# Layer norm, turned x tiles and the weights of heads 0 and 1 in the opening of an eight-core transformer layer: another order

**Profiler page.** How to read it: one execution, slowest core, us unless ns; L and a number is a source line. 1 busy time by engine, 2 the same in 40 slices (tenths; PEclk the granted TensorE clock), 3 DMA queues, 4 the chain that set the end, 5 groups by cost and what they waited for, 6 DMA issues and landing times.

```text
span 4364.1 us, 57364 instructions; the slowest of 8 cores (4335.7 to 4364.1 us)
## 1 busy us (share of the span) xinstructions
PE 4116.5 (94%) x19634; PEld 1894.7 (43%) x19634; DVE 1153.2 (26%) x2021; ACT 939.0 (22%) x1702; POOL 121.1 (3%) x232
## 2 busy tenths in 40 slices
PE   3689989899878999999999999999999999999999
PEld 1244444444433444444444444444444444444444
DVE  3346656566654111111111111111110000000000
ACT  2235555555554111111111111111110000000000
POOL 0000000000000000000000000000000000000000
PEclk9899999999999999999999999999999999999999
DMA  6142242322222434433443443444336776667763
GB/s 167 58 80 54 50 85 66 71 66 58 60 53 67 113 82 105 96 92 90 105 89 92 95 105 83 99 96 88 93 93 206 248 231 208 224 198 248 231 189 115
DMA packets 237299, 507.34 MB, mean 116 GB/s; under 512 B 18912, under 2 KB 101088, under 8 KB 232160
## 3 DMA queue, kind: packets, MB, share of 16 engines
q0 software_dynamic: 31040, 134.23, 17.5%
q1 hardware_dynamic: 118944, 201.66, 13.9%
q10 hardware_dynamic: 87040, 167.79, 12.3%
HBM read 545.56 MB, written 100.66 MB: 148 GB/s over the span
## 4 chain that ended last, share of the span: by engine, by line
PE 83%; issue 5%; ACT 4%; DVE 4%; DMA 3%; ACTq 0%; DVEq 0%; SPq 0%; POOL 0%; POOLq 0%
PE pb L734 25%; PE pb L703 20%; PE pb L714 20%; PE pb L522 5%; PE pb L545 4%; ACT at L1037 2%; DMA w<-wkq 2%; PE pb L620 2%; PE pb L603 1%; PE pb L690 1%; PE pb L724 1%; DMA xt<-x 1%; PE pb L504 1%; DVE ln_stats L794 1%; DMA whi<-wkq 1%
## 5 line engine op out<-in xcount | busy, mean ns | idle before, releaser
L734 PE MATMUL pb<-wring,u_sl 128*128 128x512 bf16 x5120 | 1107.2, 379 | 3.2 <-DVE foldst L952 3.2
L703 PE MATMUL pb<-xnT,w1sl 128*128 128x512 bf16 x4096 | 927.3, 379 | 0.0
L714 PE MATMUL pb<-xnT,w3sl 128*128 128x512 bf16 x4096 | 925.8, 379 | 0.0
L734 PEld LDWEIGHTS pb<-wring,u_sl 128*128 128x128 bf16 x5120 | 501.3, 98 | 609.0 <-issue 6.5
L703 PEld LDWEIGHTS pb<-xnT,w1sl 128*128 128x128 bf16 x4096 | 401.0, 98 | 483.6 <-issue 1.4
L714 PEld LDWEIGHTS pb<-xnT,w3sl 128*128 128x128 bf16 x4096 | 400.8, 98 | 483.3
L948 DVE TENSOR_TENSOR hidst<-silust,pb 128x512 bf16<-128x512 f32 x256 | 176.1, 688 | 1546.9 <-ACT silust L1086 1544.3
L522 PE MATMUL pb<-xnT,whi 128*128 128x512 bf16 x2048 | 526.9, 387 | 2.8 <-ACT xnT L982 2.8
L1090 ACT ACTIVATE ust<-pb 128x512 bf16<-128x512 f32 x256 | 152.9, 597 | 1602.1 <-PE pb L690 1602.1
L1037 ACT ACTIVATE at<-pb,rstdk 128x512 bf16<-128x512 f32 (+3 forms) x640 | 385.4, 619 | 200.7 <-PE pb L603 171.6
L880 DVE TENSOR_TENSOR acc<-acc,at 128x512 f32<-128x512 f32 (+3 forms) x512 | 304.9, 595 | 211.2 <-ACT at L1037 162.8
(11 more groups left out here) (79 smaller groups left out, 1558.3 us busy)
## 6 DMA issues: line engine op xcount, KB each, us to landing
wring<-wcat ACTq DMA_DIRECT2D x320, 512.0 KB, 5.2
w<-wkq SPq DMA_DIRECT2D x64, 512.0 KB, 4.0
w1sl<-w POOLq DMA_DIRECT2D x64, 512.0 KB, 5.7
w3sl<-w POOLq DMA_DIRECT2D x64, 512.0 KB, 8.0
w2f<-w2p POOLq DMA_DIRECT2D x64, 512.0 KB, 10.0
u_scr<-ust SPq DMA_DIRECT2D x256, 128.0 KB, 3.2
wcat<-foldst SPq DMA_DIRECT2D x128, 256.0 KB, 3.7
u_sl<-u_scr SPq DMA_DIRECT2D x32, 1024.0 KB, 7.7
```

Of the source, the lines that this page charges most:

```text
L703: mm = pe.matmul(ps_g[cb][:], w1sl[bb][:, dc * 128:(dc + 1) * 128], xnT[:, dc * T + tc * 512: dc * T + tc * 512 + 512], start=(dc == 0), s ...
L714: mm = pe.matmul(ps_u3[cb][:], w3sl[bb][:, dc * 128:(dc + 1) * 128], xnT[:, dc * T + tc * 512: dc * T + tc * 512 + 512], start=(dc == 0), ...
L734: return pe.matmul(ps_d[i][:], u_sl[:, kb * 512 + ttl * 128: kb * 512 + ttl * 128 + 128], wring[n % NWR][:, (kb % 2) * 1024 + dd5 * 512: ( ...
```

**Starting point.**

| | before |
|---|---|
| median of 3 runs | 4367.66 us (lowest 4366.67 us) |
| profiled execution, its own time | 4365.62 us |
| span of its slowest core | 4364.1 us (eight cores: 4335.7 to 4364.1) |
| TensorE busy | 4116.5 us, 94% of the span |
| VectorE, ScalarE, GpSimd busy | 1153.2, 939.0, 121.1 us |
| DMA moved | 507.34 MB, mean 116 GB/s |

**Task.**

```python
xn = layernorm(x)                                  # over 2048 features
q, k, v = xn @ Wq.T, xn @ Wk.T, xn @ Wv.T          # 16 heads of 128
q = layernorm(q * gamma + beta) * 128 ** -0.5      # k likewise, without the factor
attn = tril(einsum('bqhd,bkhd->bhqk', q, k) ** 2)
o = einsum('bhqk,bkhd->bqhd', attn, v) / (attn.sum(-1) + eps)
attention = o @ Wo.T
hidden = fwht(silu(xn @ W1.T) * (xn @ W3.T))       # Hadamard transform over 8192
out = x + attention + hidden @ W2.T
```

**Patch.** The list LEAD now holds single groups of four turns (T, 68 of them: four for the low part of tile 0, which are groups 4 to 7, and four for every tile) and quarters of a projection (P and V, four matmuls each). From the second quarter of tokens on, groups of turns stand after two of every three such pieces. ScalarE's rstd of tile j + 2 stands behind the copy of tile j's last group. The loads of whi of heads 0 and 1 by GpSimd are dropped: ScalarE casts them from w32, as the first half of L. GpSimd's load of the first value slab waits for the third x tile, and the last x tiles are loaded ahead of head 1's f32 weights.

```diff
+LEAD = [("T", 0), ("T", 1), ("T", 2), ("T", 3), ("L", 0), ("L", 1), ("T", 4), ("T", 5), ("T", 6), ("T", 7),
+        ("L", 2), ("L", 3)]
+LEAD += [("T", n) for n in range(8, 20)] + [("R", 0)]
+_turns = list(range(20, 4 * NTT + 4))
 for _tc in range(NTC):
+    _work = [("P", 8 * _tc + k) for k in range(8)] + [("V", 16 * _tc + k) for k in range(16)]
+    for _k, _w in enumerate(_work):
+        LEAD.append(_w)
+        if _k % 3 and _turns:
+            LEAD.append(("T", _turns.pop(0)))
+        if _k == 6:
+            LEAD.append(("C", 2 * _tc))
+        if _k == 10:
+            LEAD.append(("C", 2 * _tc + 1))
+        if _k == 15 and _tc == 0:
+            LEAD.append(("F", 0))
+        if _tc == 3 and _k in (3, 8, 13, 18):
+            LEAD.append(("L", 4 + _k // 5))
+        if _k == 17 and _tc == 3:
+            LEAD.append(("S", 0))
...
+    def turn(n):
+        return (0, n // 4, n % 4) if n < 8 else ((n - 4) // 4, 0, n % 4)
+    def wait_heads(eng, h):
+        if h < 2:
+            eng.wait_ge(w_cast, 4 * h + 4)
+        else:
+            eng.wait_ge(w_in[h % 2], 16 * (h // 2))
...
-        for j in range(4, 14):
+        for j in range(4, NTT):
             sp_x(sp, j)
         sp_w32(sp, 4)
         sp_w32(sp, 5)
-        for j in range(14, NTT):
-            sp_x(sp, j)
...
     def pool_program(pool):
-        pool_heads(pool, 0)
+        pool.wait_ge(xt_in[2], 16)
         pool_values(pool, 0)
-        pool_heads(pool, 1)
         pool_values(pool, 1)
...
             elif what == "P":
-                for dc in range(NDC):
-                    pe_project(pe, n, dc)
+                for dc in range(n % 4 * 4, n % 4 * 4 + 4):
+                    pe_project(pe, n // 4, dc)
             elif what == "V":
-                for dc in range(NDC):
-                    pe_value(pe, n, dc)
+                for dc in range(n % 4 * 4, n % 4 * 4 + 4):
+                    pe_value(pe, n // 4, dc)
...
     def dve_low(dve, n):
-        dve.wait_ge(w_in[h % 2], 16 * (h // 2 + 1))
+        if h < 2:
+            dve.wait_ge(w_cast, n + 1)
+        else:
+            wait_heads(dve, h)
...
     def dve_lead(dve):
             if what == "T":
-                if n + 1 < NTT:
-                    dve_norm(dve, n + 1)
-                if n + 2 < NTT:
-                    dve_stats(dve, n + 2)
+                j, lo, dq = turn(n)
+                if dq == 0 and not lo and j + 1 < NTT:
+                    dve_norm(dve, j + 1)
+                    if j + 2 < NTT:
+                        dve_stats(dve, j + 2)
...
+    def act_cast(act, n):
+        h, q = divmod(n, 4)
+        act.wait_ge(w32_in[n % 2], 16 * (n // 2 + 1))
+        act.activation(whi[h][:, q * 1024:(q + 1) * 1024], w32[n % 2][:], AF.Copy).then_inc(w_cast, 1)
...
     def act_lead(act):
             if what == "T":
-                if n + 2 < NTT:
-                    act_rstd(act, n + 2)
+                j, lo, dq = turn(n)
                 act_turned(act, n)
-            elif what == "P":
-                act_project(act, n)
+                if dq == 3 and not lo and j + 2 < NTT:
+                    act_rstd(act, j + 2)
+            elif what == "L":
+                act_cast(act, n)
+            elif what == "P" and n % 4 == 3:
+                act_project(act, n // 4)
```

More of the change, by code:

```diff
@@ L144, in stats_before @@
     return 1 + sum(1 for s in KEY_STATS if s <= step)
-LEAD = [("T", 0), ("L", 0), ("L", 1), ("T", 1), ("L", 2), ("L", 3), ("T", 2), ("T", 3), ("R", 0)]
+LEAD = [("T", 0), ("T", 1), ("T", 2), ("T", 3), ("L", 0), ("L", 1), ("T", 4), ("T", 5), ("T", 6), ("T", 7),
+        ("L", 2), ("L", 3)]
+LEAD += [("T", n) for n in range(8, 20)] + [("R", 0)]
+_turns = list(range(20, 4 * NTT + 4))
 for _tc in range(NTC):
[L152 to L160, removed]
+    _work = [("P", 8 * _tc + k) for k in range(8)] + [("V", 16 * _tc + k) for k in range(16)]
[13 more added lines that the diff above has]
+            LEAD.append(("S", 0))
 def build_program():
@@ L296, in build_program @@
     ln_xn, ln_tr, ln_ev = sem("ln_xn"), sem("ln_tr"), sem("ln_ev")
+    w_cast = sem("w_cast")
     w_in, w32_in, wlo_done, v_in = sems("w_in", 2), sems("w32_in", 2), sem("wlo_done"), sem("v_in")
@@ L431, in pool_heads @@
     def pool_heads(pool, h):
-        if h >= 2:
-            pool.wait_ge(y_mm, (h - 1) * 8)
-            pool.wait_ge(wlo_done, (h - 1) * 4)
+        pool.wait_ge(y_mm, (h - 1) * 8)
+        pool.wait_ge(wlo_done, (h - 1) * 4)
         pool.dma_start(out=whi[h % 2][:], in_=wkq_d[h]).then_inc(w_in[h % 2], 16)
@@ L469, in pool_program, with pe_turn_in @@
             pool.dma_start(out=w2f[bb][:], in_=w2p_d[blk * 128:(blk + 1) * 128, :]).then_inc(w2f_in[bb], 16)
[L472 to L487, removed]
+    def pe_turn_in(pe, n):
+        j, lo, dq = turn(n)
+        src = xnlon if lo else xnbf[j % 2]
+        if dq == 0:
+            pe.wait_ge(ln_xn, 3 + j)
+        if n >= 2:
+            pe.wait_ge(ln_ev, n - 1)
+        else:
+            pe.wait_ge(bet_c, 3)
+        for kk in range(4):
+            dc = dq * 4 + kk
+            mm = pe.matmul(ps_tr[n % 2][:, kk * 128:(kk + 1) * 128],
+                           src[:, dc * 128:(dc + 1) * 128], ident, start=True, stop=True)
+        mm.then_inc(ln_tr, 1)
     def pe_low(pe, h, k):
@@ L492, in pe_low @@
             pe.wait_ge(wlo_done, 4 * h + 4)
-            pe.wait_ge(w_in[h % 2], 16 * (h // 2 + 1))
+            wait_heads(pe, h)
             if h == 0:
@@ L929, in dve_lead @@
                 dve_low_out(dve, 0)
-            elif what == "V":
-                dve_value(dve, n)
+            elif what == "V" and n % 4 == 3:
+                dve_value(dve, n // 4)
             elif what == "C":
@@ L970, in act_rstd, with act_turned @@
         act.activation(rstd_t[jb][:], rstd_t[jb][:], AF.Exp, scale=-0.5).then_inc(ln_rstd, 1)
[L972 to L982, removed]
+    def act_turned(act, n):
+        j, lo, dq = turn(n)
+        act.wait_ge(ln_tr, n + 1)
+        src = ps_tr[n % 2][:].rearrange("p (k t) -> p k t", k=4)
+        if lo:
+            dst = xnloT[:].rearrange("p (dc t) -> p dc t", dc=NDC)[:, dq * 4:(dq + 1) * 4, :]
+        else:
+            dst = xnT_v[:, dq * 4:(dq + 1) * 4, j * 128:(j + 1) * 128]
+        act.activation(dst, src, AF.Copy).then_inc(ln_ev, 1)
+    def act_cast(act, n):
+        h, q = divmod(n, 4)
+        act.wait_ge(w32_in[n % 2], 16 * (n // 2 + 1))
+        act.activation(whi[h][:, q * 1024:(q + 1) * 1024], w32[n % 2][:], AF.Copy).then_inc(w_cast, 1)
     def act_project(act, n):
```

**Predicted.** Until the first attention step one chain across engines, with none full, was taken to bound the kernel, and TensorE afterwards. 4367.7 - 69 (quarters) - 27 (start) = 4272 us, range 4257 to 4292.

**Effect.** New time over old: 0.9762, so faster.

The changed kernel takes 0.9762 of the time before, 95% interval 0.9746 to 0.9779: 4367.3 us become about 4263 us (4262.29 and 4263.27 us). The plain median of its six runs, 4574.71 us, says nothing on the change, since it counts runs in which one die showed a lower granted clock, which the ratio leaves out.

A forecast was written before the change was run, and what follows sets the result against it.

The forecast's parts named there:

- The quarters: Opening, three quarters of tokens with turns: rstd behind the copies and projections between turns hide the chain; about 82 us together, 69 gone.
- stalls of 10 to 20 us: Stalls behind VectorE's in-order copies could take back 10 to 20 us of the forecast gain.
- The start: Ahead of the first projection: x waits behind slab and weights; start near 51 us instead of 78.3, 27 us gone.
- The rest: Behind the opening: TensorE is full, so the time gained earlier carries through to the end; no further term counted.
- The feared case: Casts and ordered waits keep quarters at 55 us, head 1's late weights hold attention some 30 us: about 4400 us; slower, 0.01.

**Why the prediction was right.**

**The quarters.** The prediction said that TensorE waits in a chain of statistics, rstd and copy that crosses three engines, and that moving the rstd behind the copies and spreading the turns would take the three quarters with turns from 151 to about 82 us. They took 77.8 us. The 82 us were added up from 23.24 us of matmuls a quarter, read at a granted clock of 0.93; at 1.00 the same matmuls take 21.55 us, 5 us less in three quarters, where the difference is 4 us. Of the stalls of 10 to 20 us that were feared behind VectorE's in-order copies TensorE shows 2.8 us of waits. The chain can be read in the trace of the kernel before, core 7, between the two halves of one turn (145.63 to 152.50 us): VectorE's norm begins only behind the copy of the centred keys, then come statistics, rstd, and only then ScalarE's copy that frees the buffer:

```profile
145.90 0.75 DVE L841 TENSOR_SCALAR ybk<-pb,betc_s 128x512 bf16<-128x512 f32 x1 [8.64 <-PE pb L570]
146.90 1.35 DVE L810 TENSOR_SCALAR xnbf<-xt,rstd,nb 128x2048 bf16<-128x2048 f32 x1 [0.18 <-DVE nb L806]
148.16 2.47 DVE L794 BATCH_NORM_STATS2 ln_stats<-xt 128x6 f32<-128x512 f32 x4
151.28 0.29 ACT L968 ACTIVATE rstd<-ln_mv,epst_s 128x1 f32<-128x1 f32 x1 [3.90 <-DVE ln_mv L799]
151.78 1.07 ACT L982 ACTIVATE xnT<-pb 128x512 bf16<-128x512 f32 x2
```

The copy at 151.78 us had its turned data since 146.2 us; it waited only because the rstd stood ahead of it on ScalarE. TensorE's waits in the projections of the opening (us in total, times, longest), before and then after, whose only waits are the last line:

```profile
PE pb L485 <- ACT xnT L982: 50.2, 12, 6.3
PE pb L522 <- ACT xnT L982: 2.8, 3, 0.9
```

```profile
PE pb L538 <- ACT xnT L1000: 2.8, 3, 0.9
```

50.2 us of waits are gone, and with them the slow matmuls behind each: before, the granted clock averaged 0.81 to 0.82 in the first two quarters, between its two levels of 1.2 and 2.4 GHz, after idle gaps of 6 us; after, with no such gap, it stays at 2.4 GHz. Together that is the main cause of the result: 73 of the 103 us of the mean core. The change makes two moves, and runs on the chip part them. With the order before and only the rstd put behind the copies the opening's projections took 123.4 us, the first of them started 7.7 us earlier (71.5 us against 79.2), and the kernel took 4302.9 us; with the new order and the rstd put ahead again they took 126.9 us and the kernel 4304 to 4310 us; before it was 172.4, with both 99.3. The gains overlap (49 and 46 us alone, 73 together), because each removes the same waits in its own way: of the 50.2 us of waits for copies the first leaves 12.3 us (core 2), the second 20.4 us (core 6).

The Trainium skill, "TensorE: Matmul & The Clock Gate", section "Architectural detail: the array is 16× 32×32, not 1× 128×128", says that ScalarE and VectorE take their instructions strictly in order. The trace agrees: in the run with the rstd put ahead, two copies that had their data stood behind a rstd that waited 6.46 us.

**The start.** The prediction put the first projection at 51 us, 27 us earlier, since VectorE had only 31.6 us of work before it and otherwise waited for x behind weights and slab. The mechanism was right: with the old loads put back in the new order the start went from 59.4 to 76.4 us (means of eight cores) and the kernel to 4283 to 4286 us, with one x tile's load taking 40.17 us of the chain ahead of it (core 2). The size was off. This is the mis-sized term of the sum: 20 us instead of 27. The estimate took away the waits for x and put no wait in their place, but the new order made one. The second pair of f32 weight quarters is asked for only after the first has been used. In the kernel before, tile 1's turn and the norm and statistics behind it stood between the two pairs and covered the transfer: asked for from 49.51 us on (core 7), the second pair was used from 57.84 us without a wait. In the new order its casts (ScalarE) and low parts (VectorE) stand ahead of tile 1's turn. The timeline of after, core 2:

```profile
28.79 1.45 SPq L362 DMA_DIRECT2D w<-wkq  x2
30.38 1.07 PE L501 MATMUL pb<-cb_s,xnbf 128*128 128x128 bf16 x8 [0.35 <-ACT xnloT L1000]
40.18 1.06 ACT L1006 ACTIVATE whi<-w 128x1024 bf16<-128x1024 f32 x1 [9.47 <-DMA w<-wkq]
42.43 1.07 ACT L1000 ACTIVATE xnT<-pb 128x512 bf16<-128x512 f32 x2
43.15 1.07 PE L501 MATMUL pb<-cb_s,xnbf 128*128 128x128 bf16 x8 [11.71 <-ACT xnT L1000]
```

And the stretch between, with the columns of the tables by stretch (its clock, too, is no reading):

```profile
31.50:40.10 8.60, 0.00 (x0) 0.00 (x0) 0.00 (x0) 0.00 (x0) 0.00 (x0) 1.00 0.93 194
```

Two groups turned by 31.45 us are copied from 42.43 us on, behind casts that wait for a transfer, and for 8.6 us no compute engine works at all, while the DMA engines are busy 0.93 of the time. This is the fault that the change mends in the quarters, made anew at the start. No run puts tile 1's turn ahead of these casts, so what it costs is not shown. What is shown is the slab's share: with the value slab held back until that pair had landed, the later quarter landed after 6.9 us instead of 10.1 and the projection started 2.8 us earlier (means of eight cores), about a third of the transfer.

The Trainium skill, "DMA: Bandwidth & Descriptors", section "Queues, rings and completion order", says that each DMA engine goes round robin between the queues that have work for it. The trace agrees in sense: the same two transfers of 512 KB took 11.4 us beside the slab from another queue and 5.1 us without it (medians, core 2); in what turn the queues were served it does not show.

**The rest.** The prediction took all behind the opening as unchanged. Two small terms were missed, both in favour: the last quarter takes 21.55 us instead of 23.24, as the clock no longer dips to 0.93; and attention is 10.2 us shorter on the mean core. The latter lies almost wholly in one wait, TensorE's for the masked scores behind a VectorE that waits for weights: 28.1 us a core before, 18.2 after. On the slowest core it is mainly four waits, where weights of a later head come late: 8.06, 6.60, 5.80 and 8.07 us before (core 7), 3.09, 6.70, 4.15 and 4.24 us after (core 2). The first of them before, with what VectorE waited for ahead of it, and after:

```profile
282.47 1.22 DVE L824 TENSOR_TENSOR wlo<-w,whi 128x1024 bf16<-128x1024 f32 x1 [10.50 <-DMA whi<-wkq]
283.98 0.27 PE L620 MATMUL pb<-at,vt 128*128 128x128 bf16 x1 [8.06 <-DVE at L865]
```

```profile
186.41 0.22 PE L636 MATMUL pb<-at,vt 128*128 128x128 bf16 x1 [3.09 <-DVE at L884]
```

Why they are shorter stays open. No single part of the change accounts for it: in the four other kernels run, whichever part they change or undo, the same wait averages 20.4 to 22.2 us a core and attention takes 1102.0 to 1104.2 us on the mean core. No run was made for it, and the attention of each kernel was profiled in one execution alone, so part of it may be spread between executions. Nor was the earlier load of the last x tiles run by itself.

**The feared case.** That casts and ordered waits hold each quarter at 55 us, and late weights of head 1 the first attention steps, did not come: quarters of 26 us, and no wait for head 1's weights behind the opening.

The sum of the mean core: 19.8 + 73.1 + 10.2 - 0.4 = 102.7 us, where 27 + 69 + 0 = 96 were forecast. A start smaller by 7 us and 14 us of quarters and attention that were not counted met in a time 9 us below the point given, 4263 against 4272, within its range. That the point lies so near is in part luck, since the two errors have opposite signs; the large term, the quarters, was right by its mechanism.

**What to carry to other kernels.**

When no engine is full and one is idle at regular intervals, read the idle engine's releaser and then what stood ahead of the releaser in its own queue: an instruction that waits for another engine must not stand before one that frees a buffer and could run at once. Moving it costs two lines and was worth 49 us of the opening's projections alone here; spreading the coupled work between independent matmuls was worth 46 us alone, and the two do not add. After a reordering, look for the same fault made anew at another place. When estimating a start, count the transfers that are only asked for after another one has been used, each with its time from issue to landing beside whatever else loads then.

**What the runs showed of the hardware.**

Of each pair of cores (0 and 1, 2 and 3, and so on) the one whose opening ended earlier also had the shorter attention, in all four pairs of all six kernels profiled: 24 of 24, although the ends of the openings differ by 0.4 to 4.1 us only. Of all other ways to pair two cores of one profile, 92 of 144 do. After the change the attention of the pairs took 1097 and 1105, 1107 and 1090, 1106 and 1094, 1105 and 1091 us. In all 24 the core with the longer attention also has the longer waits of TensorE for scores behind weights that come late (after: 14.6 and 25.4 us on cores 0 and 1). That the core that asks first for the weights gets them first would explain it; no run shows that it does. The Trainium skill, "DMA: Bandwidth & Descriptors", section "Measured (HBM→SBUF, 128 partitions, SWDGE, issued from GpSimd)", says that two cores share one memory domain and each gets about half when both stream. The pairs fit that; no run here loads one core alone, so it is not shown.
